# Router steps scheduled one by one, and more fp32 products split into three single passes, in a two-layer transformer kernel

## The diff under test

Three things are changed. First, two of the router's steps are cut in two (`route3` into `route3` and `route3i`, `route4` into `route4` and `route4m`), each piece with its own planned time, so that other VectorE steps can be ordered between them; several planned times move with it (among them the planned window length of layer 1, `LEN0`). Second, the 36 down products of the last phase become three single passes: ScalarE copies the hidden tile rounded to fp32r (`part_hi`), VectorE makes the remainder (`part_lo`), and the down weights of layer 2 are split on GpSimd ahead of time like those of gate and up, so that there are 35 pieces to split where there were 26; the last phase loads 6 weight tiles per chunk where there were 5. Third, the 64 key and query products of layer 2 become three single passes: ScalarE rounds `h` once per phase (`a_hi`), GpSimd makes its remainder (`a_lo`), and the attention weights of layer 2 are split once on GpSimd (`aw_part`). Values stay a plain fp32 product.

```diff
@@ -56,7 +57,8 @@
 
 
 PIECE = 4
-PIECES = [(l, m, c) for l in range(2) for c in range(0, CHUNKS[l], PIECE) for m in range(2)]
+PIECES = [(l, m, c) for l in range(2) for c in range(0, CHUNKS[l], PIECE) for m in range(2 + l)]
+PIECES0 = 2 * CHUNKS[0] // PIECE
...
@@ -96,6 +98,16 @@
 
     p, c = chunk_of(n)
     return routed0(p) + c - SHARED[layer(p)] + 1
+
+
+def parted(p):
+
+    return p == PHASES - 1
+
+
...
@@ -121,7 +133,7 @@
     return 0 if i < SIL1 - SIL0 else max(n - SIL1 + 1, NB * CHUNKS[0])
 
 
-LEN0, LEN1, GAP, LENT = 23.28, 34.8, 27.0, 22.0
+LEN0, LEN1, GAP, LENT = 23.98, 34.8, 27.0, 22.0
 
 
 def window(w):
@@ -138,22 +150,24 @@
 PLAN = [{"k": -0.62, "q": -0.474, "set0": 0.24, "set1": 0.332, "set2": 0.424, "set3": 0.498, "set4": 0.601,
          "set5": 0.7, "set6": 0.792, "set7": 0.887, "shift": 0.84, "pv": 3.421, "out": 1.112, "out_tr": 0.647,
          "v": 0.057, "a_tr": 0.2, "proj": 0.3, "mean": 0.433, "var": 0.586, "route": 0.754, "route_exp2": 1.21,
-         "route5": 1.29, "w_tr": 1.4, "gate": 0.01, "gate_step": 0.039, "up": 0.6, "up_step": 0.182,
...
-         "weigh": 3.0, "down": 2.8, "late": 0.0},
-        {"k": -0.607, "q": -0.5, "set0": -0.4, "set1": -0.285, "set2": -0.17, "set3": -0.033, "set4": 0.075,
-         "set5": 0.185, "set6": 0.3, "set7": 0.415, "shift": 2.7, "ln": 0.493, "ln_step": 0.128, "pv": 4.8,
-         "out": 0.963, "out_tr": 0.9, "v": 0.204, "a_tr": 0.103, "proj": 0.124, "mean": 0.317, "var": 0.5,
-         "route": 0.66, "route5": 0.896, "w_tr": 1.042, "mean0": -3.675, "var0": -3.356, "gate": 0.01,
-         "gate_step": 0.038, "up": 0.356, "up_step": 0.064, "weigh": 1.24, "down": 4.373, "late": 0.0},
+         "route5": 1.29, "w_tr": 1.3092, "gate": 0.01, "gate_step": 0.039, "up": 0.6, "up_step": 0.182,
+         "weigh": 3.0, "down": 2.8, "late": 0.0, "route3": 4.6, "route3i": 4.7, "route4": 6.6, "route4m": 6.7},
+        {"k": -0.6199, "q": -0.5, "set0": -0.4156, "set1": -0.2787, "set2": -0.17, "set3": -0.0306,
+         "set4": 0.075, "set5": 0.185, "set6": 0.3, "set7": 0.415, "shift": 2.7, "ln": 0.493, "ln_step": 0.128,
+         "pv": 4.8, "out": 0.963, "out_tr": 0.9, "v": 0.204, "a_tr": 0.103, "proj": 0.124, "mean": 0.317,
+         "var": 0.4998, "route": 0.66, "route5": 0.8502, "w_tr": 1.0486, "mean0": -3.675, "var0": -3.356,
+         "gate": 0.01, "gate_step": 0.038, "up": 0.356, "up_step": 0.064, "weigh": 1.3581, "down": 4.373,
+         "late": 0.0, "route3": 4.6, "route3i": 4.7, "route4": 6.9696, "route4m": 9.1815},
         {"score": 0.008, "score_step": 0.134},
         {"gate": 0.252, "gate_step": 0.044, "up": 0.649, "up_step": 0.128, "weigh": 2.271, "down": 2.969,
          "late": 0.0},
-        {"gate": 0.049, "gate_step": 0.111, "up": 0.208, "up_step": 0.112, "weigh": 4.915, "down": 2.809,
-         "late": 0.0},
+        {"gate": 0.049, "gate_step": 0.111, "up": 0.208, "up_step": 0.112, "weigh": 6.0, "down": 5.0,
+         "late": 0.0, "part": 2.6},
         {"k": -0.607, "q": -0.5, "set0": -0.4, "set1": -0.285, "set2": -0.17, "set3": -0.045, "set4": 0.075,
          "set5": 0.185, "set6": 0.3, "set7": 0.415, "shift": 2.7, "ln": 0.493, "ln_step": 0.128, "pv": 4.8,
-         "out": 0.963, "out_tr": 0.9, "v": 0.204, "a_tr": 0.103, "proj": 0.124, "mean": 0.317, "var": 0.5,
-         "route": 0.66, "route5": 0.896, "w_tr": 0.981}]
+         "out": 0.963, "out_tr": 0.9, "v": 0.204, "a_tr": 0.103, "proj": 0.124, "mean": 0.317, "var": 0.5092,
+         "route": 0.66, "route5": 0.896, "w_tr": 0.981, "route3": 4.6, "route3i": 4.7, "route4": 6.6,
+         "route4m": 6.7}]
 
 
 
...
@@ -220,7 +234,7 @@
         put(t2 + 3 + 2 * k, kind, 0)
 
     for n, (l, m, c) in enumerate(PIECES):
-        t = -50 + 12.0 * n if l == 0 else window(6)[0] + 30.0 * (n - 8)
+        t = -50 + 12.0 * n if l == 0 else window(6)[0] + 20.0 * (n - PIECES0)
         put(t, "piece_load", n)
         put(t + 4, "piece_split", n)
         put(t + 7.5, "piece_store", n)
...
@@ -298,11 +312,13 @@
             put(a + 1.0, "route1", p)
             put(a + 2.6, "route_exp", p)
             put(a + 3.4, "route2", p)
-            put(a + 4.6, "route3", p)
-            put(a + 6.6, "route4", p)
+            put(a + max(z["route3"], 3.5), "route3", p)
+            put(a + max(z["route3i"], z["route3"]), "route3i", p)
+            put(a + max(z["route4"], z["route3i"], z["route3"]), "route4", p)
+            put(a + max(z["route4m"], z["route4"]), "route4m", p)
             if l == 0:
                 put(w + d * z["route_exp2"], "route_exp2", p)
-            a = w + d * z["route5"]
+            a = max(w + d * z["route5"], a + max(z["route4m"], z["route4"]) + 0.2)
             put(a, "route5", p)
             a = w + d * z["w_tr"]
             put(a, "w_tr", p)
...
@@ -327,6 +343,21 @@
     a = window(HALF - 1 - LEAD)[0] + LEN0 * max(PLAN[0]["k"], PLAN[0]["q"]) + 1.5
     put(a, "aw_load", 0)
     put(a + 4, "aw_scale", 0)
+    put(a + 4.1, "aw_part", 0)
+    put(a + 4.2, "aw_part", 1)
+
+    for p in range(NB, PHASES):
+        z = plan(p)
+        w, d = window(NG * p - LEAD)
+        u, e = window(NG * p - LEAD - 1)
+        a = u + e * max(plan(p - 1)["k"], plan(p - 1)["q"]) + 2.0
+        k = w + d * min(z["k"], z["q"])
+        if p == NB:
+            a = max(a, window(28)[0] + 15.6)
+        elif p > NB:
+            a = max(a, window(NG * p)[0] + d * PLAN[1]["var0"] + 3.6)
+        put(a, "a_hi", p)
+        put(max(a + 0.7, min(a + 0.35 * e, k - 2.5)), "a_lo", p)
...
@@ -342,6 +373,9 @@
                 put(up - z["weigh"], "weigh", n)
             put(up, "up", n)
             put(up + 0.9, "hidden", n)
+            if parted(p):
+                put(up + 1.7, "part_hi", n)
+                put(up + z["part"], "part_lo", n)
             put(up + z["down"], "down", n)
...
-        wsc = nc.dram_tensor("wsc", [sum(CHUNKS), P, 5, P], F32, kind="Internal").ap()
+        wsc = nc.dram_tensor("wsc", [sum(CHUNKS), P, 7, P], F32, kind="Internal").ap()
...
@@ -438,6 +472,11 @@
         ones = cst[:, C_ONES:C_ONES + P]
         epsc = cst[:, C_ONE2 + 1:C_ONE2 + 2]
         aw = sb("aw", [P, A_O])
+
+        awh = sb("awh", [P, A_V], F32R)
+        awl = sb("awl", [P, A_V], F32R)
+        ahi = sb("ahi", [P, TOK], F32R)
+        alo = sb("alo", [P, TOK], F32R)
...
-        wl = sb("wl", [P, RING, 5, P], F32R)
+        wl = sb("wl", [P, RING, 6, P], F32R)
...
+
+        hi, lo = qst, kst
...
                     for k, part in enumerate((slo, shi)):
-                        sp.dma_start(wsc[c:c + PIECE, :, 2 * m + k, :].rearrange("c p d -> p c d"),
+                        sp.dma_start(wsc[c:c + PIECE, :, 1 + 2 * m + k, :].rearrange("c p d -> p c d"),
...
                     wait(sp, "dn", n - RING + 1)
                     sp.nop(nofuse=True)
-                    sp.dma_start(wl[:, n % RING, :, :].bitcast(F32), wsc[c + CHUNKS[0] * layer(p), :, :, :])\
-                        .then_inc(wl_in[n % RING], 16)
+                    first, parts = (1, 6) if parted(p) else (0, 5)
+                    sp.dma_start(wl[:, n % RING, 0:parts, :].bitcast(F32),
+                                 wsc[c + CHUNKS[0] * layer(p), :, first:first + parts, :]).then_inc(wl_in[n % RING], 16)
...
+                elif kind == "aw_part":
+                    pool.wait_ge(S["aw_in"], 16)
+                    if n == 1:
+                        pool.wait_ge(S["scaled"], 1)
+                    c = A_Q if n else A_K
+                    nc.gpsimd.tensor_copy(awh[:, c:c + 512], aw[:, c:c + 512]).then_inc(S["aw_h"], 1)
+                    pool.wait_ge(S["aw_h"], n + 1)
+                    nc.gpsimd.tensor_tensor(awl[:, c:c + 512], aw[:, c:c + 512], awh[:, c:c + 512].bitcast(F32), ALU.subtract)                       .then_inc(S["aw_l"], 1)
+                elif kind == "a_lo":
+                    pool.wait_ge(S["a_hi"], n - NB + 1)
+                    nc.gpsimd.tensor_tensor(alo[:, :], h_of(n), ahi[:, :].bitcast(F32), ALU.subtract)\
+                        .then_inc(S["a_lo"], 1)
                 elif kind == "shift_add":
                     pool.wait_ge(S["sh_r"], n + 1)
                     v = qst[:, n % STACKS, :]
...
+                        pool.wait_ge(S["a_lo"], i)
                         pool.wait_ge(S["v_mm"], n)
                     nc.gpsimd.tensor_scalar(h[:, :], xc0[:, :], modb[:, i, o0 + 1:o0 + 2], modb[:, i, o0:o0 + 1], ALU.mult,
...
@@ -770,15 +824,20 @@
                         pe.wait_ge(S["a_in"], 32)
                         pe.wait_ge(S["alph_r"], 1)
                     if n == HALF:
-                        pe.wait_ge(S["aw_in"], 16)
-                        pe.wait_ge(S["scaled"], 1)
+                        wait(pe, "aw_l", 1 if k == "k" else 2)
                     if p < NB:
                         wait(pe, "p_h", p + 1)
                     else:
-                        wait(pe, "hr0", p - NB + 1)
+                        wait(pe, "a_lo", p - NB + 1)
```

(78 more changed lines are left out.)

## What the kernel has to compute

```python
# layer 2, attention
qkv = x @ w_qkv.T                                   # keys, queries, values
attn = jnp.einsum('bhsd,bhtd->bhst', q, k) * scale
attn = stablemax3(attn, axis=-1)                    # cubic for x >= 0, its reciprocal form below
out = jnp.einsum('bhst,bhtd->bhsd', attn, v)
return out @ w_out.T + b_out

# layer 2, mixture of experts: 32 experts of width 128, top 4, and a shared expert of width 512
logits = flat.astype(jnp.float32) @ router_w.T + router_bias
scores = jax.nn.softmax(logits, axis=-1)
topk_scores, topk_idx = jax.lax.top_k(scores, TOPK)
topk_scores = topk_scores / jnp.clip(topk_scores.sum(axis=-1, keepdims=True), 1e-12, None)
h = jax.nn.silu(jnp.einsum('nd,ehd->neh', flat, gate_w)) * jnp.einsum('nd,ehd->neh', flat, up_w)
expert_out = jnp.einsum('neh,edh->ned', h, down_w)
sel = jnp.take_along_axis(expert_out, topk_idx[:, :, None], axis=1)
out = (sel * topk_scores.astype(flat.dtype)[:, :, None]).sum(axis=1)
out = out + jax.nn.silu(flat @ sgate_w.T) * (flat @ sup_w.T) @ sdown_w.T
```

## The kernel as it stood

| what | value |
|---|---|
| median of 3 executions | 2243.42 us |
| the profiled execution, time / span | 2248.06 us / 2246.3 us |
| PE busy | 1982.6 us (88%) |
| ACT busy | 1631.4 us (73%) |
| DVE busy | 1551.6 us (69%) |
| POOL busy | 686.3 us (31%) |
| stretch 1500 to 1750 us: PE / ACT / DVE busy of 250 us | 231.49 / 214.94 / 194.86 us |
| stretch 2150 to 2247 us: PE / ACT / DVE / POOL busy of 97 us | 88.80 / 23.60 / 34.37 / 44.24 us |
| PE share of the chain that ended last | 59% |

### One profiled run, no edit

The page is one execution under the profiler, slowest core; times in us unless marked ns, Lnnn a source line. Parts: engine busy times, 40 slices in busy tenths (PEclk is TensorE's granted clock), DMA queues, the critical chain, the costliest instruction groups (busy, mean ns, idle before and its releaser), DMA issues.

```text
span 2246.3 us, 27647 instructions
## 1 busy us (share of the span) xinstructions
PE 1982.6 (88%) x8784; PEld 917.8 (41%) x8784; DVE 1551.6 (69%) x2352; ACT 1631.4 (73%) x1718; POOL 686.3 (31%) x572
## 2 busy tenths in 40 slices
PE   6778989888898887777899998998998998999999
PEld 2223434333343333323344444444444444444456
DVE  5666676676666666767778778777777787786443
ACT  4456666666666664787888888897888888888932
POOL 1203233323333231121333233232331433333335
PEclk8669999999999998889999999999999999999999
DMA  4212243424243332021253443453452643444656
GB/s 133 77 64 73 79 121 93 126 84 126 88 119 109 105 95 61 29 84 34 85 175 117 132 150 119 126 184 91 141 170 80 178 126 118 153 125 137 191 163 205
DMA packets 153486, 262.04 MB, mean 117 GB/s; under 512 B 14912, under 2 KB 48576, under 8 KB 153344
## 3 DMA queue, kind: packets, MB, share of 16 engines
q1 hardware_dynamic: 152048, 259.07, 37.6%
q10 hardware_dynamic: 1296, 1.20, 0.2%
HBM read 241.73 MB, written 21.89 MB: 117 GB/s over the span
## 4 chain that ended last, share of the span: by engine, by line
PE 59%; DVE 19%; ACT 12%; issue 7%; DMA 2%; POOL 1%; DVEq 0%; ACTq 0%; SPq 0%; POOLq 0%
PE ps L915 14%; PE ps L905 8%; DVE mx L1215 7%; PE ps L842 6%; PE ps L813 6%; PE ps L907 6%; PE ps L906 6%; PE ps L781 4%; DVE sil L1299 4%; ACT pr L1011 3%; ACT pr L1017 2%; ACT sil L1079 2%; PE ps L826 2%; DVE pr L1244 1%; ACT pr L1035 1%
## 5 line engine op out<-in xcount | busy, mean ns | idle before, releaser
L1215 DVE TENSOR_REDUCE mx<-ps 128x2 f32<-128x1024 f32 x512 | 625.0, 1222 | 196.4 <-PE ps L813 192.8
L688 POOL TENSOR_TENSOR sil<-sil,wbr 128x512 f32<-128x512 f32 x384 | 485.4, 1285 | 587.4 <-ACT sil L1079 381.6
L905 PE MATMUL ps<-hhi,wl 128*128 128x512 f32 x832 | 488.8, 588 | 46.9 <-DVE kst L1196 19.4
L915 PE MATMUL ps<-sil,wl 128*128 128x512 f32 x832 | 455.7, 630 | 21.4 <-DVE sil L1299 17.5
L1299 DVE TENSOR_TENSOR sil<-sil,ps 128x512 f32<-128x512 f32 x416 | 284.8, 685 | 178.0 <-PE ps L907 169.7
L1009 ACT ACTIVATE pr<-ps 128x1024 f32<-128x1024 f32 x256 | 261.9, 1023 | 179.2 <-PE ps L819 176.0
L1079 ACT ACTIVATE sil<-ps 128x512 f32<-128x512 f32 x416 | 248.0, 598 | 175.9 <-PE ps L907 170.4
L813 PE MATMUL ps<-kst,qst 32*128 32x512 f32 x1024 | 269.6, 521 | 114.6 <-DVE mx L1215 47.3
L907 PE MATMUL ps<-hhi,wl 128*128 128x512 f32 x832 | 332.1, 399 | 0.0
L906 PE MATMUL ps<-hlo,wl 128*128 128x512 f32 x832 | 331.8, 399 | 0.0
L1244 DVE SCALAR_TENSOR_TENSOR pr<-pr,ps 128x1024 f32<-128x1024 f32 x256 | 310.5, 1213 | 30.5 <-ACT pr L1011 30.1
(11 more groups left out here) (163 smaller groups left out, 1675.7 us busy)
## 6 DMA issues: line engine op xcount, KB each, us to landing
wl<-wsc SPq DMA_DIRECT2D x416, 320.0 KB, 3.0
wbr<-w_rows SPq DMA_DIRECT2D x320, 256.0 KB, 3.8
wsc<-sil SPq DMA_DIRECT2D x52, 256.0 KB, 3.4
sil<-in_ffg SPq DMA_DIRECT2D x13, 256.0 KB, 3.2
wsc<-in_ffd SPq DMA_DIRECT2D x13, 256.0 KB, 3.8
sil<-in_ffu SPq DMA_DIRECT2D x13, 256.0 KB, 3.8
pr<-in_xT SPq DMA_DIRECT2D x8, 256.0 KB, 2.7
xa<-in_xT SPq DMA_DIRECT2D x8, 256.0 KB, 3.3
```

The costliest lines, as they stand in the source:

```text
L688: nc.gpsimd.tensor_tensor(v, v, wbr[:, e % WBR, :], ALU.mult).then_inc(S["t_r"], 1)
L905: mm(m, w[0], hhi[:, p % 2, :], start=True, stop=False)
L915: mm(ps[:, B_ACC, :], wl[:, n % RING, 4, :].bitcast(F32), sil[:, sil_slot(n), :], start=(c == 0), stop=(c == CHUNKS[layer(p)] - 1)).then_i ...
L1215: ve.tensor_reduce(mx[:, n // PAIRS % 2, q, j:j + 2], ps[:, score_bank(n):score_bank(n) + 2, :], AX.X, ALU.max).then_inc(S["s_red"], 1)
```

## Timing with the edit

Run time went down by 0.64%.

The changed kernel took 2230.34 us (median of 7 executions, 2227.17 to 2237.78) against 2244.18 us before (7 executions on the same chip): 13.8 us less, ratio 0.9936 with a 95% interval of 0.9915 to 0.9957. Measured again, beside the last three experiments, it took 2233.86 us against 2241.62 us: 7.8 us less, ratio 0.9958 (0.9942 to 0.9975).

What follows compares the result with a forecast made beforehand. TensorE was taken to bound the kernel where the change acts. Down products 5, keys and queries 7, router 7 and layer 1 0 sum to 19 us off 2243: 2224 us, range 2208 to 2243.

Steps and rivals of the forecast that it cites:

- the down products: Last phase: three single passes instead of fp32 save 0.17 us per chunk, 6 us over 36 chunks, counted as 5 us.
- the keys and queries: Layer 2: 64 products give back 0.17 us each, 11 us of TensorE; with 8 more ScalarE copies, counted as 7 us.
- the router: Layer 2: cubic step between the pieces takes 1 to 1.5 us off TensorE's 3.25 us stop, perhaps 6 phases: 7 us.
- layer 1: 9 more weight splits on GpSimd, which has room, and a moved timetable: 0, give or take 4 us.
- the fear that the next silu would be held up: Rounding copies hold up the silu (36 x 0.6 = 22 us), layer 2's gains become other waits: about 2260 us.

Runs made afterwards that it cites:

- the last three experiments: The changed kernel with one change each: remainder of h made later, 2224.48 us; LEN0 alone put back, 2228.87 us; router's steps together again, 2239.98 us.

## Review

### Why the prediction was right on the whole and wrong in one step

The forecast was 2224 us, 19 us less, in the range 2208 to 2243; 2230.34 us was measured, 13.8 us less, and 7.8 us less when it was measured again (2233.86 against 2241.62 us). The direction and the range held. A phase below is one batch in layer 2, taken as the mean of five between the starts of its attention projections. The sum was 5 us from the down products, 7 us from the keys and queries, 7 us from the router, and nothing from layer 1.

**The main cause of the measured gain is the router taken apart.** With the router's steps put together again and everything else as in the changed kernel, it took 2239.98 us, no different from before (0.9995, interval 0.9978 to 1.0013), against 0.9958 (0.9942 to 0.9975) for the changed kernel on the same chip. Some 5 us of the down products ought to remain in it, and the interval reaches only to 4.9 us; where the rest went stays open. The new order without any of the new products took 2227.91 us against 2241.3 us before, as much gain as the whole change.

The prediction had the mechanism right, that the cubic step is let through between the pieces and TensorE's stop shrinks by 1 to 1.5 us: it fell from 3.25 to 2.08 us. But most of this does not last. The router steps that were let wait now stand ahead of the next cubic step, which loses 1.03 us of the 1.16 again; 0.36 us are gained at the one behind. At full clock a phase with the full stop took 154.91 us (one phase stayed at full clock) against 154.41 us in the changed kernel: 0.5 us. What the sum left out, and what makes up for it, is the clock. Behind the full stop the granted clock was 0.50 for 5 us and 0.85 for 5 more in one phase, and it fell in all five phases of the kernel before. Behind the stop of 2.08 us it stayed at 1.00 in two phases of five of the changed kernel and was 0.66 over 5 us in another; in the new order with every product plain it stayed up in four of five, and with only the keys and queries plain in two of five. With the full stop a phase took 157.20 us where its mean clock was 0.98. In all, the sum gave the router 1.2 us a phase. With the single-pass keys and queries taking the router apart brought 1.3 us (155.95 to 154.63), and with plain ones the new order brought 2.4 us (156.44 to 154.07). So the size of the router's step was near, but it came about in another way than the prediction says, and that is luck.

**The step that failed is that of the keys and queries.** The prediction gave it 7 us: 64 products, 0.17 us each, 11 us of TensorE time, most of which was to be kept because TensorE seemed to bound the phase. The price of a product was near: TensorE was busy for 1.1 us less per phase of eight products, 0.14 us each. The phase did not get shorter by it. With plain keys and queries in the new order it took 154.07 to 154.19 us, with the single passes 154.59. In the old order, in which the router step named below took 0.29 us all the same, the single passes did bring 0.4 us a phase (156.44 to 156.05). What takes the gain away is the subtraction that makes the low part of `h`, 1.30 us on GpSimd. It started 0.27 us ahead of a router step of VectorE that reads two SBUF tiles, and this step then took 1.18 us instead of 0.29, ahead of the cubic step for which TensorE waits; that wait was 0.44 us with plain keys and queries and 1.32 us here. It is a wait of its own, 4.6 us ahead of the router's stop. With the subtraction moved behind the router, and nothing else changed, the step took 0.29 us, a phase 153.46 us, and the whole 2224.48 us against 2233.86 us of the changed kernel on the same chip. Placed so, the products give 0.6 us a phase over the plain ones (154.07 to 153.46), still less than the 1.1 us of TensorE time, as only part of that time stands in the chain: 0.15 to 0.19 us come at three of the phase's four pairs of key and query products, and nothing at the fourth. The prediction weighed the new copies on ScalarE and put the subtraction on GpSimd at nothing, without a reason.

The Trainium skill, page "SBUF — State Buffer", section "Who interferes with whom", states that a VectorE instruction with two SBUF inputs contends with a GpSimd instruction that reads SBUF, since its second input comes through the interface the two share, and that the order of issue decides which of the two is blocked. The traces agree: `rsc<-ex,r`, two SBUF inputs, started behind the subtraction and ended 0.15 us behind its end, while `sil<-sil,ps`, with one input in PSUM, kept its 0.69 us beside a GpSimd product.

**The down products of the last phase came out as forecast.** A chunk was to go from 2.24 to 2.07 us and went to 2.04; 5 us were counted and 4.8 us measured from the last projection to the last result (107.4 to 102.5 us). With these products alone put back the stretch took 107.9 us; the whole time was 2232.05 us (0.9953), between the two measurements of the changed kernel, so only the traces show these 5 us. The copy (0.63 us) and the subtraction (0.69 us) of a chunk fitted into 2.04 us, and the fear that the next silu would be held up did not come true: TensorE ran its nine passes 0.23 us apart. The 36 chunks times 0.20 us would be 7.2 us; less comes out, and the first chunks behind the router and the 1.2 us that TensorE waits for the last remainders are part of what is not gained.

**Layer 1 was forecast at 0, give or take 4 us.** The profiled traces differ by -5.7 us before the first attention projection and by +5.2 us from there to the tenth. The first is of the size that the same order shows by itself: two traces with an identical order of TensorE's steps up to there had 164.3 and 159.9 us. It goes with the clock: in the first 160 us the mean granted clock was 0.73 in the first of these and in the kernel before (164.4 us), 0.78 in the second, and 0.81 in the changed kernel (158.7 us). Putting back the moved window length of layer 1 made the kernel no slower (2228.87 against 2233.86 us). The second stretch took between 1045.6 and 1053.0 us in the ten traces, with no pattern by what was changed; what sets it stays open.

So the total was in the range by luck in its parts: too much was counted for the keys and queries (7 us, while in the new order they cost 0.4 to 0.5 us a phase), and too little for the new order (7 us, while alone it brought 13.4). The forecast of 19 us less lies at the edge of the first measurement's interval (0.9915 to 0.9957, 9.6 to 19 us) and outside the second's (0.9942 to 0.9975, 5.6 to 13 us). The subtraction on GpSimd accounts for most of what is missing: with it moved the kernel was 17 us below before (2224.48 against 2241.6 us).

### What to carry to other kernels

Where a kernel runs in a fixed order, taking a row of small steps apart so that the one step that another engine waits for can pass can be worth more than making that engine's products cheaper, as it was here: price a stop of TensorE with the slower clock behind it, read the clock of the stretch that follows, and look at what the postponed steps delay next. TensorE time taken out is gained only as far as it stands in the chain; a busy share of 93% did not mean that it did. When work is given to GpSimd because it idles, look at which VectorE steps with two SBUF inputs it will run beside, and put it where VectorE's second input is in PSUM; here such steps kept their time (0.69 us) beside GpSimd.

### What the runs showed of the hardware that was not expected

- A router step of 128x128 elements on VectorE took 0.29 us alone and 1.18 us when a GpSimd subtraction of 1.30 us had started 0.27 us earlier. The new order makes a second such pair, also without the new products: `lg<-lg,r` takes 0.91 us where it took 0.29. In the changed kernel it starts 0.53 us behind GpSimd's product of the layer norm (1.28 us) and ends 0.16 us behind its end.
- A stop of 3.25 us was followed by a lower granted clock in all five phases before (0.50 for 5 us in the one shown) and in four of five with the router's steps together again. Waits of 1.32 and 2.08 us, with 2.6 us of work between them, were followed by one in three of five phases, and 0.44 and 2.08 us in none of five with the subtraction moved. Phases with the same steps took 154.91, 155.90 and 157.20 us at a mean clock of 1.00, 0.99 and 0.98.
- Single passes of 512 columns followed each other at 0.23 us at full clock and at 0.43 us in the stretch at 0.50. The Trainium skill, page "TensorE: Matmul & The Clock Gate", section "Wait — 56ns, not 53.3ns?", states 215.7 ns warm and 426.7 ns cold for back-to-back matmuls of 512 columns; the traces agree at the low clock and lie some 5% above it at the high one.
